# Attention in a two-layer gated block: where the normalised rows are turned into columns

**Profile.** One profiled execution on the slowest core, in us unless ns is written; L12 is line 12 of the kernel. 1 busy time (PEld: TensorE's weight loads), 2 busy tenths in 40 slices (PEclk: granted clock), 3 DMA queues, 4 the chain that ended last, 5 costly groups with the idle time before them and its releaser, 6 DMA issues. The chain is left out here.

```text
span 844.3 us, 17398 instructions
## 1 busy us (share of the span) xinstructions
PE 752.6 (89%) x5413; PEld 576.9 (68%) x5414; DVE 568.7 (67%) x1191; ACT 404.6 (48%) x833; POOL 388.5 (46%) x419
## 2 busy tenths in 40 slices
PE   3699999799997999999999889599999169999988
PEld 2578888556664777777777568388887137777766
DVE  2678888799862666666666444379998756666653
ACT  2166666466663444444444424176666124444434
POOL 2435564545545465655656300435453335565630
PEclk9999999989999999999999987799999579999999
DMA  5102222141335555555555282113323412222219
GB/s 168 53 27 94 94 89 90 61 151 50 127 125 154 150 159 161 165 159 161 159 161 161 85 251 75 50 32 107 112 95 95 161 39 70 82 82 81 84 57 299
DMA packets 53344, 96.59 MB, mean 114 GB/s; under 512 B 9382, under 2 KB 32298, under 8 KB 53132
## 3 DMA queue, kind: packets, MB, share of 16 engines
q1 hardware_dynamic: 43564, 69.00, 26.4%
q0 software_dynamic: 9696, 26.49, 9.3%
HBM read 75.88 MB, written 19.58 MB: 113 GB/s over the span
## 5 line engine op out<-in xcount | busy, mean ns | idle before, releaser
L1083 POOL DMA_INDIRECT expert_rows_out<-l_e_y,dest_of_slot x101 | 99.7, 987 | 124.4 <-DVE l_e_y L1211 124.4
L1127 PE MATMUL l_e_ps_y<-weights,l_e_hh 128*128 x808 | 137.9, 273 | 0.4 <-DVE l_e_hl L1202 0.4
L1164 ACT CAST l_e_hh<-l_e_ps_t 128x512 f16<-128x512 f32 x101 | 59.1, 585 | 137.6 <-PE l_e_ps_t L1118 137.6
L1109 PE MATMUL l_e_ps_h<-weights,l_e_xh 128*128 x404 | 121.8, 384 | 2.9 <-DVE l_e_h_pre L1194 2.1
L787 POOL DMA_INDIRECT l_xin<-rows_normalised,row_of_slot x101 | 99.0, 981 | 42.4 <-issue 36.7
L1127 PE MATMUL l_e_ps_y<-weights,l_e_hl 128*128 x404 | 110.1, 273 | 0.0
L1202 DVE TENSOR_TENSOR l_e_hl<-l_e_ps_t,l_e_hh 128x512 f16<-128x512 f32 x101 | 69.8, 691 | 32.5 <-ACT l_e_hh L1164 32.5
L1127 PEld LDWEIGHTS l_e_ps_y<-weights,l_e_hh 128*128 128x128 f16 x808 | 79.0, 98 | 9.1 <-issue 0.9
L622 PE MATMUL l_ps_ta<-l_vals,weights 128*128 128x102 f32 (+1 forms) x640 | 78.0, 277 | 0.0
L1109 PE MATMUL l_e_ps_h<-weights,l_e_xl 128*128 x202 | 77.5, 384 | 0.0
L622 PEld LDWEIGHTS l_ps_ta<-l_vals,weights 128*128 128x128 f32 (+1 forms) x640 | 74.1, 192 | 0.2
(11 more groups left out here) (212 smaller groups left out, 1566.1 us busy)
## 6 DMA issues: line engine op xcount, KB each, us to landing
weights<-in_weights SPq DMA_DIRECT2D x32, 512.0 KB, 3.7
l_e_b<-in_biases SPq DMA_DIRECT2D x62, 256.0 KB, 3.4
d_stage<-in_weights SPq DMA_DIRECT2D x18, 512.0 KB, 4.0
weights<-expert_rows_out SPq DMA_DIRECT2D x16, 384.0 KB, 5.8
rows_normalised<-l_rows_n SPq DMA_DIRECT2D x32, 128.0 KB, 1.7
weights<-expert_rows_out SPq DMA_DIRECT2D x16, 256.0 KB, 6.3
weights<-in_biases SPq DMA_DIRECT2D x1, 3072.0 KB, 10.0
x_all<-in_x SPq DMA_DIRECT2D x4, 512.0 KB, 7.4
```

Source lines behind the costliest of these rows:

```text
L1083: nc.gpsimd.indirect_dma_start(self.yg, bass.IndirectOffsetOnAxis(ap=self.dest_of_slot[:, c:c + 1], axis=0), y[:, c % 2, :], None).then_in ...
L1109: mm = nc.tensor.matmul(ps_h[:], part[:, t % 2, c, :], weight(t, w, c * HID, HID), start=(c == 0 and part is xh and w == 0), stop=(c == DC ...
L1127: mm = nc.tensor.matmul(ps_y[:, t % 2, 0:D], part[:, t % 2, c, :], weight(t, w, DC * HID + c * D, D), start=(c == 0 and part is hh and w = ...
L1164: nc.scalar.copy(hh[:, t % 2].rearrange("p c t -> p (c t)"), ps_t[:]).then_inc(hh_ready, 1)
```

**Timings so far.**

| | before |
|---|---|
| median of 3 runs | 841.17 us |
| the profiled execution's own time | 846.01 us |
| its span | 844.3 us |
| TensorE busy | 752.6 us (89%) |
| VectorE busy | 568.7 us (67%) |
| ScalarE busy | 404.6 us (48%) |
| GpSimd busy | 388.5 us (46%) |
| mean granted TensorE clock | 0.953 |

**Task.**

```python
def _layernorm(x, axis=-1, eps=1e-05):
    m = jnp.mean(x, axis=axis, keepdims=True)
    v = jnp.var(x, axis=axis, keepdims=True)
    return (x - m) / jnp.sqrt(v + eps)
...
    x = x + jnp.tanh(g_xattn[0]) * _L0_xattn_ref(_layernorm(x, axis=-1), ctx_1024, ctx_1024, mask_Bx1x1xS2_bf1, ...)
    x = x + jnp.tanh(g_ffn[0]) * _L0_ffn_ref(_layernorm(x, axis=-1), ...)   # 2 shared halves, 3 of 15 experts
    x = x + jnp.tanh(g_xattn[1]) * _L1_xattn_ref(_layernorm(x, axis=-1), ctx_1024, mask_BxS2_ik0, ...)   # no output projection
    x = x + jnp.tanh(g_ffn[1]) * _L1_ffn_ref(_layernorm(x, axis=-1), ...)   # 2 of 8 experts
```

**Patch.** The output rows are no longer turned by TensorE. ScalarE casts the high half from `rows_n` itself, as rows, VectorE subtracts it as rows, both into a new buffer `parts` (128 x 512 fp16, a single one), and one transposing DMA per tile on SyncE's queue writes both halves as columns to `xt`. The logits matmul waits for that DMA, and the next tile's cast waits for it too. The waits that guarded PSUM's `ps_tx` for these rows are gone.

```diff
--- before.py
+++ after.py
@@ -455,6 +455,7 @@
             rec, att = sb("rec", [P, HEADS, 1], F32), sb("att", [P, HEADS, HD], F32)
             att_t = sb("att_t", [P, DC, P], F32) if out_proj else None
             based = sb("based", [P, D], F32) if cfg["shared"] else None
+            parts = sb("parts", [P, 2, D], F16)
             stats, mv1 = sb("stats", [P, 2, 6], F32), sb("mv1", [P, 2, 2], F32)
 
             ps_s = psb("ps_s", [P, NQ, 512])
@@ -473,6 +474,7 @@
             att_turned, att_t_ready, proj_done, bo_added = (sem(x) for x in ("att_turned", "att_t_ready", "proj_done", "bo_added"))
             x_updated, sums_done, spread_done, mean_done, rstd_done = (sem(x) for x in ("x_updated", "sums_done", "spread_done", "mean_done", "rstd_done"))
             rows_ready, rows_high, rows_low, base_step = (sem(x) for x in ("rows_ready", "rows_high", "rows_low", "base_step"))
+            rows_turned = sem("rows_turned")
             logits_done, logits_out, w_high, w_low = (sem(x) for x in ("logits_done", "logits_out", "w_high", "w_low"))
             staged = [sem("w_staged0"), sem("w_staged1")]
             self.rows_stored, self.biases_in = [sem("rows_stored0"), sem("rows_stored1")], sem("biases_in")
@@ -495,6 +497,9 @@
                         c = n - OUT
                         sp.wait_ge(rows_ready, c + 1)
                         sp.dma_start(self.xd[c * P:(c + 1) * P, :], rows_n[:, c % 2, :]).then_inc(self.rows_stored[c % 2], 16)
+                        sp.wait_ge(rows_low, c + 1)
+                        sp.dma_start_transpose(self.xt[:, :, :, c * P:(c + 1) * P].rearrange("p w c t -> p (w c) t"),
+                                               parts[:].rearrange("p w d -> p (w d)")).then_inc(rows_turned, 16)
                 if not cfg["shared"]:
                     src = ins[f"biases{L}"].rearrange("e n -> (e n)").unsqueeze(0).broadcast_to([P, E * BCOLS])
                     sp.dma_start(self.bias_rows(E).rearrange("p e n -> p (e n)"), src).then_inc(self.biases_in, 16)
@@ -516,7 +521,7 @@
                         pool.wait_ge(rstd_done, c + 1)
                         if c >= 2:
                             pool.wait_ge(self.rows_stored[c % 2], 16 * (c // 2))
-                            pool.wait_ge(tx_turned, n + 2)
+                            pool.wait_ge(rows_low, c - 1)
                         nc.gpsimd.tensor_scalar(rows_n[:, c % 2, :], self.x[:, c, :], self.mean[:, c:c + 1], self.rstd[:, c:c + 1],
                                                 ALU.subtract, ALU.mult).then_inc(rows_ready, 1)
                     if inside(n - UPD):
@@ -555,8 +560,6 @@
                         for r, chunks in enumerate(rounds):
                             if r == 1:
                                 pe.wait_ge(xn_t_ready, min(n + 3, NT))
-                                if n - OUT >= 1:
-                                    pe.wait_ge(rows_low, n - OUT)
                             if r == 2 and n >= 1:
                                 pe.wait_ge(att_done, n)
                             for i, c in enumerate(chunks):
@@ -580,23 +583,15 @@
                                 mm = nc.tensor.matmul(ps_q[:, j * P:(j + 1) * P], wq[:, c, j * P:(j + 1) * P], xn_t[:, a % 2, c, :],
                                                       start=(c == 0), stop=(c == DC - 1))
                         mm.then_inc(q_done, 1)
-                    if inside(n + 3) or inside(n - OUT):
+                    if inside(n + 3):
+                        a = n + 3
                         if inside(n):
                             pe.wait_ge(pt_ready, NR * n + 2)
-                        elif n < 0 and n + 3 >= 1:
-                            pe.wait_ge(xn_t_ready, n + 3)
-                        elif n >= NT:
-                            pe.wait_ge(rows_low, n - OUT)
-                        if inside(n + 3):
-                            a = n + 3
-                            pe.wait_ge(xn_ready, a + 1)
-                            for j in range(DC):
-                                mm = nc.tensor.transpose(ps_tx[:, j * P:(j + 1) * P], xn[:, a % 2, j * P:(j + 1) * P], self.ident[:])
-                        if inside(n - OUT):
-                            c = n - OUT
-                            pe.wait_ge(rows_ready, c + 1)
-                            for j in range(DC):
-                                mm = nc.tensor.transpose(ps_tx[:, D + j * P:D + (j + 1) * P], rows_n[:, c % 2, j * P:(j + 1) * P], self.ident[:])
+                        elif a >= 1:
+                            pe.wait_ge(xn_t_ready, a)
+                        pe.wait_ge(xn_ready, a + 1)
+                        for j in range(DC):
+                            mm = nc.tensor.transpose(ps_tx[:, j * P:(j + 1) * P], xn[:, a % 2, j * P:(j + 1) * P], self.ident[:])
                         mm.then_inc(tx_turned, 1)
                     if out_proj and inside(n - 1):
                         pe.wait_ge(att_t_ready, n)
@@ -605,7 +600,7 @@
                         mm.then_inc(proj_done, 1)
                     if inside(n - LOG):
                         c = n - LOG
-                        pe.wait_ge(rows_low, c + 1)
+                        pe.wait_ge(rows_turned, 16 * c + 16)
                         if inside(n):
                             pe.wait_ge(pt_ready, NR * n + NR)
                         else:
@@ -654,8 +649,10 @@
                         nc.scalar.copy(xn_t[:, (n + 3) % 2].rearrange("p c t -> p (c t)"), ps_tx[:, 0:D]).then_inc(xn_t_ready, 1)
                     if inside(n - OUT):
                         c = n - OUT
-                        act.wait_ge(tx_turned, n + 4)
-                        nc.scalar.copy(self.xt[:, 0, :, c * P:(c + 1) * P], ps_tx[:, D:2 * D].rearrange("p (c t) -> p c t", c=DC)).then_inc(rows_high, 1)
+                        act.wait_ge(rows_ready, c + 1)
+                        if c >= 1:
+                            act.wait_ge(rows_turned, 16 * c)
+                        nc.scalar.copy(parts[:, 0, :], rows_n[:, c % 2, :]).then_inc(rows_high, 1)
                     if inside(n):
                         e, m = n // 2, n % 2
                         act.wait_ge(staged[m], 16 * e + 16)
@@ -703,11 +700,9 @@
                     nc.vector.tensor_scalar(rows_n[:, c % 2, :], self.x[:, c, :], self.mean[:, c:c + 1], self.rstd[:, c:c + 1],
                                             ALU.subtract, ALU.mult).then_inc(rows_ready, 1)
 
-                def columns_low(c):
+                def parts_low(c):
                     dve.wait_ge(rows_high, c + 1)
-                    at = slice(c * P, (c + 1) * P)
-                    nc.vector.tensor_tensor(self.xt[:, 1, :, at], ps_tx[:, D:2 * D].rearrange("p (c t) -> p c t", c=DC),
-                                            self.xt[:, 0, :, at], ALU.subtract).then_inc(rows_low, 1)
+                    nc.vector.tensor_tensor(parts[:, 1, :], rows_n[:, c % 2, :], parts[:, 0, :], ALU.subtract).then_inc(rows_low, 1)
 
                 def maxima(a):
                     dve.wait_ge(scores_done, a + 1)
@@ -755,7 +750,7 @@
                     if inside(n - 1):
                         weight_low(n - 1)
                     if inside(n - OUT):
-                        columns_low(n - OUT)
+                        parts_low(n - OUT)
                 dve.wait_ge(logits_done, NT)
                 nc.vector.scalar_tensor_tensor(out=self.logits[:, :, 0:E], in0=ps_l, scalar=1.0 / WSCALE,
                                                in1=self.bg_row[:, 0:E].unsqueeze(1).broadcast_to([P, NT, E]), op0=ALU.mult, op1=ALU.add).then_inc(logits_out, 1)
```

**Predicted.** The prediction took TensorE to bound the steady steps of both attention loops. Its terms, -5 us for removed transposes, +6 for loop ends and +3 for weight loads, gave 4 us more: 845 us, range 834 to 875.

**Effect.** Run time went up by 0.83%.

The changed kernel takes 850.2 us (median of 20 runs, 844.8 to 856.76) against 843.16 us before (20 runs beside them, 839.01 to 849.39). The ratio is 1.0083, with a 95% interval of 1.0057 to 1.0108: slower by 0.8%, 7.0 us. The profiled execution took 853.65 us, its span is 851.9 us. A ratio in this document is estimated over all runs of its series and can differ by about 0.001 from the quotient of the two medians beside it. One run of 35 of the kernel before, in the series of the experiments, was in a slower state and is left out of the ratios.

The account below looks back on a forecast made before the run.

Parts of the forecast that it names:

- no difference over 2%: Whole kernel: time within 2% of the kernel before, chance 0.60, against 0.07 for faster and 0.33 for slower.
- The gain in the steady steps: Steady steps of both attention loops: two transposes fewer save TensorE 0.22 us per step, about 5 us in all.
- The DMA hidden in the steady steps: Steady steps: the transposing DMA lands in 2.5 to 3 us, within 4.4 us in layer 1, 6.5 in layer 0.
- The round trips at the ends of the loops: End of each loop: cast, subtraction and DMA unhidden, last three tiles one after another; 3 us per layer, 6 in all.
- The weight load behind the transposing DMA: SyncE's queue: next weight load has 1.8 us of slack; holding about 1.5 us is free, 3 us counted for longer.
- The copies that keep their sizes: Both loops: ScalarE's and VectorE's copies stay the same size, about 0.4 us each.
- The sum: Whole kernel: -5 for steady steps, +6 for loop ends, +3 for weight loads, or 4 us: 845 us.
- The feared case: SyncE's queue held 5 us, weight loads about 3.5 us late, half in each of some 28 steps: 890 us.

**Why the prediction was right, and where its terms were not.**

The forecast was 845 us, 834 to 875 us, with no difference over 2% as the likeliest case. The time was 850.2 us and the ratio 1.0083, so range and case held; 2 of the 5 us by which it was short are the kernel before, which takes 843.16 us over 20 runs and not 841.17.

The main cause of the loss of 7.0 us is the end of each attention loop. Nothing is left there to hide the chain of cast, subtraction and transposing DMA, 3.4 us for each of the last two tiles; these round trips cost 6.4 us in the two layers. In layer 1 a weight load that is late behind such a DMA, and the fall of TensorE's clock that followed, cost 3.6 us more. The steady steps gave 4.9 us back. With the last three tiles of each layer given back to TensorE, and the other 26 of the 32 DMAs kept, the ratio was 0.9999 instead of 1.0083; that edit took away the round trips and the fall of the clock together.

- **The gain in the steady steps, forecast at 5 us: right.** TensorE has no gap there, and two transposes less shorten a step by 0.22 us (7.47 to 7.25 us, 6.61 to 6.39 us). From the second group of scores matmuls to the last, both layers together gained 4.87 us.
- **The DMA hidden in the steady steps, forecast to land in 2.5 to 3 us against 4.4 us of slack: right.** It lands in 2.4 us, and no steady logits matmul waits. The Trainium skill advises the same ("DMA: Bandwidth & Descriptors", Rules for kernel authors): issue a DMA early and wait on its semaphore late, so that its fixed cost overlaps. The trace agrees with both sides of it: with a step of over 6 us in between the DMA cost nothing, with nothing in between its 2.4 us stood in full.
- **The round trips at the ends of the loops, forecast at 3 us for each layer: right, in mechanism and in size.** They are 3.64 us in layer 0 and 2.74 us in layer 1, by the stretch from the last value matmuls to the last logits (8.64 to 12.28 us, 6.81 to 9.55 us). A part of them was the single buffer, as the forecast had it: with a second buffer for the two halves the ends shrank by 2.27 and 1.04 us and the ratio was 1.0025.
- **The weight load behind the transposing DMA, forecast at 3 us spread over the steps: near in size by luck, wrong in place and mechanism.** The forecast took a DMA that holds SyncE's queue for up to 1.5 us as free and counted 3 us for steps in which it would hold it longer. It held 1.20 us in nearly all of them, and the steady steps lost nothing. But with the wait for the low half it made the loads 1.8 us later, which is all the slack that a steady step of layer 1 has. In the last steps of layer 1 there is less: the last two groups of value matmuls were 4.9 us apart before, against 6.6 us in a steady step. There the load made ScalarE wait 1.79 us, the last value matmuls began 1.5 us later, and, after TensorE's idle time, ran 2.1 us longer at 1.2 GHz (4.57 instead of 2.46 us). With the loads a step earlier, both went and the end of layer 1 shrank by 3.19 us. The fall of the clock is 2.1 of the 3.6 us, and no term of the forecast had it.
- **The copies that keep their sizes, about 0.4 us each: wrong for one of them.** ScalarE's casts took 0.42 us, but VectorE's subtraction took 0.95 us in 9 of the 16 tiles of layer 0. It cost no time, since VectorE waits for TensorE in these steps.
- **The sum** was -5 + 6 + 3 = 4 us over the 841 us known then. In the loops the trace has -4.87 + 6.4 + 3.6 = 5.1 us; the rest up to 7.0 us lies outside the loops and is left open.
- **The feared case, a DMA that holds the queue for 5 us and 890 us in all,** did not come: 1.20 us.

It stays open which idle time brings the clock down. It fell after waits of 1.57 and 0.92 us in the changed kernel, and after 1.59 and 0.92 us with a second buffer. With the last three tiles given back to TensorE the load was as late (1.66 us of idle time), but two transposes by TensorE stood just ahead of the value matmuls, the second wait was 0.51 us, and the clock stayed at 2.4 GHz; no run here varied that alone.

**What to carry to other kernels.**

Work moved from a busy engine to a DMA is gained in the steady part of a pipeline and paid for where it drains: count the steps that have nothing behind them, and add the whole round trip for each, or keep the old way for the last tiles, which turned 0.8% slower into no loss, and, together with weight loads issued a step earlier, into 0.4% faster. A DMA instruction also takes its place in the issuing queue: look which load stands behind it, and how much slack that load has in the shortest step and not in the usual one. And a buffer that is read by a DMA wants a second copy sooner than one that is read by an engine, since the wait for it includes the landing.

**What the runs showed of the hardware that was not expected.**

A transposing DMA of 128 KB in fp16 (128 x 512) went as 544 packets, all of them under 512 bytes: the queue's count rose by 17,408 for 32 of them (43,564 to 60,972), and the count of packets under 512 bytes by the same number (9,382 to 26,790). It holds SyncE's queue for 1.20 us, against 0.33 us for a plain store.

The Trainium skill ("DMA: Bandwidth & Descriptors", Anatomy of one DMA) has a fixed cost of about 2.0 us, most of it completion, and 436 GB/s for the data, in a fit for another way of issuing; the estimate from it for 128 KB is 2.3 us. The transposing DMA came near it, at 2.4 us. The plain store of the same size did not: it landed in 1.7 us in layer 0 of the kernel before.

The subtraction for the low half takes two tensors from SBUF now, where one came from PSUM. In layer 0, beside GpSimd's work, it takes over twice as long in 9 of the 16 tiles; the timeline after, first VectorE's line, then GpSimd's:

```profile
128.97 0.95 DVE L705 TENSOR_TENSOR l_parts<-l_rows_n,l_parts 128x256 f16<-128x256 f32 x1
```

```profile
128.55 1.08 POOL L518 TENSOR_TENSOR x_all<-x_all,l_bo_row 128x256 f32<-128x256 f32 x1
```

It took 0.95 us there against 0.42 us before the change, and against 0.42 us in the three steps of layer 0 (from 136.22 us on) in which no GpSimd instruction ran beside it. The Trainium skill ("SBUF — State Buffer", SBUF: two separate sides) says that a VectorE instruction with two inputs in SBUF and a GpSimd instruction that reads SBUF lock each other out for a whole instruction. The trace fits it, since the GpSimd instruction ends at 129.63, inside the long one. In the steady steps of layer 1 the delay is on the other side: the subtraction kept 0.42 us (622.54), and the GpSimd instruction beside it, which began at 621.99 while VectorE was busy with a weight's low half, took 1.98 us, where it took 1.73 us before. What decides which side waits was not varied by any run. The longer subtraction cost no time in layer 0, as VectorE waits for TensorE in these steps anyway.
